# One transformer block on one core: attention turns ordered batch by batch, feed-forward weights quantised inside them, token tiles alone in front

## The chip, the cores and the metric

One core of one Trainium2 chip. The metric is the device time of one execution in microseconds; the median of three runs is given. Less is better.

## The reference

Two batches of 1024 tokens, width 512. The block is an embedding with a rank-16 addition, attention with 16 heads of 32, and a gated feed-forward layer whose weights and activations are rounded to fp8 values with one scale per row.

```python
h = weight[x] + 2.0 * (lora_A[x] @ lora_B)
# attention on layernorm(h): causal softmax(q k^T / sqrt(32)) v, then W_out
h = h + attn(layernorm(h), W_qkv, W_out)
# _qlinear: w_scale = max|W row| / 448; qw = fp8(W / w_scale)
#           y = qx * scale_x @ (qw * w_scale).T * scale
g, u = qlinear(x, w_gate), qlinear(x, w_up)     # 1408 rows of 512 each
t = silu(g) * u
h = h + qlinear(quantised t, w_down)            # 512 rows of 1408
```

## The kernel before

Every engine has its own queue of instructions, written out in a fixed order; they meet at semaphores. The program has three blocks, one after the other, with a barrier of all engines between them.

**prepare** (L149 to L561). Its loop `steps` goes over 26 row tiles of the feed-forward weights (4 of w_down with 1408 columns, 22 of w_gate and w_up with 512) and, beside them, over the 16 token tiles. For a weight tile VectorE takes the row maximum (L379), its scale and reciprocal, ScalarE scales the rows (L469), VectorE makes the rounding step and adds it (L397, L400, L403), GpSimd subtracts it (L341), TensorE transposes (L519), ScalarE copies out (L479). For a token tile GpSimd gathers embedding and low-rank rows (L322) and makes 1/sqrt (L329, L332), TensorE transposes the low-rank rows (L527) and multiplies (L531), VectorE adds (L411) and normalises (L414, L419, L425), TensorE transposes (L538), and the result is kept as a high and a low part in `xT` (L490, L430), all 2048 tokens of it.

**attend** (L564 to L1111). Eight turns, one for each group of four heads and each batch: group 0 batch 0, group 0 batch 1, group 1 batch 0 and so on. Turn i does the scores, exponentials and values of turn i beside the projections and row maxima of turn i+1. A turn has 12 steps of four slots, 48 in all; `turns` (L728) walks them on every engine, and in each slot first `attend_slot` and then the pieces of `AT` for the next turn:

- k projections ahead of slot 0, q at slots 0 and 1, v at slots 6 and 9, the transposes of v at 12 and 14 (L888, L901);
- in every second turn the transposes of the next group's attention weights at slots 15 to 18 (L895, ScalarE L994, VectorE L1061);
- from slot 19 on 48 score tiles for the row maxima (TensorE L911 and L914, VectorE L1070), with three PSUM banks `work` taken in turn by all pieces.

In the turn itself TensorE makes score tiles (L970, L973) into two buffers `scoresT`, ScalarE their exponentials (L1021), TensorE the values (L931) and the denominators (L943), GpSimd sums the exponentials (L687; in the last turn VectorE does) and normalises (L858). The next scores into a buffer of `scoresT` wait for the exponential that read it. SyncE and GpSimd issue the copies that stack q and k. The loads of the feed-forward weights into the place of `xT` are issued in turn 6.

**feed** (L1114 to L1498). Transposes of W_out (L1459, L1292), then for 16 token tiles the output projection (L1442), normalisation and quantisation, gate and up (L1453), the product and its quantisation, the down projection (L1482). In its steady state VectorE is never idle.

Of the kernel before, what the change touches and what calls it, by code (L numbers as in the profile page):

```python
# [22 lines left out]

# [38 lines left out]
SHIFT = 2.0 ** 20  # L62


def build(nc, x, tok_w, lora_a, lora_b, w_qkv, w_out, w_gate, w_up, w_down, up_idx, down_idx, out):
# [7 lines left out]
    with ExitStack() as top:  # L73
        identf = top.enter_context(nc.sbuf_tensor("identf", [P, P], F32))
        identb = top.enter_context(nc.sbuf_tensor("identb", [P, P], BF16))
        onesf = top.enter_context(nc.sbuf_tensor("onesf", [P, HD], F32))
        xT = top.enter_context(nc.sbuf_tensor("xT", [P, 2, KC, B * S], F32R))

        w_rows = top.enter_context(nc.sbuf_tensor("w_rows", [P, KC, D], F32))

        flat = xT[:, :, :, :].rearrange("p a k n -> p (a k n)").bitcast(F32)
        ends = [0]
        for words in (KC * I_FF, NI * D // 2, NF * P):
            ends.append(ends[-1] + words)
        wguT, wdT, srow = (flat[:, i:j] for i, j in zip(ends, ends[1:]))
        feed_weights = (wguT.bitcast(BF16).rearrange("p (k n) -> p k n", k=KC),
                        wdT.bitcast(BF16).rearrange("p (k n) -> p k n", k=NI),
                        srow, w_rows[:, :, :])
        half = I_FF // 2
        scales = wscale_dram.to_broadcast([P, NF * P])  # L90
        feed_loads = [(feed_weights[0], wguT_dram),
                      (feed_weights[1], wdT_dram.rearrange("(k p) n -> p k n", p=P)),
                      (srow[:, 0:D], scales[:, 0:D])]
        for k in range(2):
            for y in range(2):
                to, begin = D + (2 * k + y) * half, D + y * I_FF + k * half
                feed_loads.append((srow[:, to:to + half], scales[:, begin:begin + half]))
        feed_loads.append((feed_weights[3], w_out.rearrange("(t p) n -> p t n", p=P)))
        w_qkv_groups = w_qkv.rearrange("(y g p) n -> y g p n", y=3, p=P)
# [23 lines left out]
def later(n, k):  # L123

    return not isinstance(n, int) or n >= k


def prepare(nc, ctx, identf, identb, onesf, xT, w_rows, w_qkv, x, tok_w, lora_a, lora_b, w_gate,
            w_up, w_down, down_idx, h_dram, wguT_dram, wdT_dram, wscale_dram):

    sb, ps, sem = allocators(nc, ctx, "prep")
    SLOTS = 4
    AHEAD = 2
    EARLY = 8
    didx = sb("didx", [P, NI], I32)  # L140
# [1383 lines left out]
```

## Time and profile before

| | |
|---|---|
| median of 3 runs | 969.47 us (968.24 to 970.54) |
| profiled execution, own time | 967.15 us |
| its span, first to last instruction | 965.4 us |
| TensorE busy | 774.3 us (80%) |
| VectorE busy | 645.7 us (67%) |
| GpSimd busy | 511.2 us (53%) |
| ScalarE busy | 418.4 us (43%) |
| mean granted TensorE clock | 0.936 |

Busy times are of the profiled execution. A TensorE clock of 1.00 is 2.4 GHz, 0.50 is 1.2 GHz. Busy time is an average over stages with different limits, so the stages are looked at one by one. The difference between span and own time lies around the instructions.

### The profile page before, as it was taken

The page shows a single profiled execution, that of the slowest core. Times are in us where ns is not written, and L with a number is a line of the kernel's source. Part 1 is how long each engine was busy: PE and PEld are TensorE (multiplying, and loading weights), DVE is VectorE, ACT ScalarE, POOL GpSimd, SP SyncE. Part 2 cuts the span into 40 slices and gives each one's busy share as a digit, 9 for nine tenths or more (in the row PEclk, how much of TensorE's full clock was granted, in tenths as well). Part 3 has the DMA queues.
Part 4 walks back from the last instruction along what each step waited for, and adds up shares of the span by engine and source line. Part 5 has one row for each costly group of instructions (what it writes and reads, how often), then busy time and mean ns, then how long its engine had stood idle before and what let it go on. Part 6 is the DMA issues. An engine that isn't in the chain of part 4 may idle for free. (4 is left out here: it accounts for less than half of the span.)

```text
span 965.4 us, 12118 instructions
## 1 busy us (share of the span) xinstructions
PE 774.3 (80%) x4197; PEld 449.8 (47%) x4197; DVE 645.7 (67%) x1038; ACT 418.4 (43%) x613; POOL 511.2 (53%) x373
## 2 busy tenths in 40 slices
PE   2545545799989999999999998997948888998864
PEld 0222223566556466565564664654323444454431
DVE  3999995192572852845638538276625999999993
ACT  2333332102524524335354253453615677667753
POOL 3968865103575743947557468474101365565542
PEclk9999996858999999999999999998959899999996
DMA  6324552504205015032070230580032112110000
GB/s 199 87 89 138 158 181 77 131 1 112 54 13 142 1 46 142 12 93 51 14 175 1 64 93 12 142 296 24 7 102 77 34 66 66 55 44 23 22 22 34
DMA packets 43823, 74.74 MB, mean 77 GB/s; under 512 B 9453, under 2 KB 20871, under 8 KB 43639
## 3 DMA queue, kind: packets, MB, share of 16 engines
q1 hardware_dynamic: 38375, 59.85, 20.9%
q0 software_dynamic: 5392, 14.16, 5.8%
q8 instruction: 33, 0.54, 0.3%
q14 instruction: 23, 0.19, 0.1%
HBM read 31.63 MB, written 16.92 MB: 50 GB/s over the span
## 5 line engine op out<-in xcount | busy, mean ns | idle before, releaser
L687 POOL TENSOR_TENSOR attn_probs<-attn_probs 128x2048 f32<-128x2048 f32 (+3 forms) x70 | 227.4, 3248 | 104.2 <-PE attn_outT L931 70.5
L1070 DVE TENSOR_REDUCE attn_part_max<-attn_work 128x1 f32<-128x512 f32 (+3 forms) x384 | 191.9, 547 | 98.8 <-PE attn_work L914 76.3
L1021 ACT ACTIVATE attn_probs<-attn_scoresT 128x1024 f32<-128x1024 f32 (+1 forms) x192 | 151.2, 811 | 132.3 <-PE attn_scoresT L973 103.7
L911 PE MATMUL attn_work<-attn_k_stack,attn_q_stack 96*128 96x512 f32 (+3 forms) x384 | 145.4, 440 | 17.1 <-DVE attn_part_max L1070 8.3
L888 PE MATMUL attn_work<-xT,attn_w 128*128 128x512 f32 x576 | 148.2, 412 | 1.3 <-DVE attn_w L1061 1.3
L970 PE MATMUL attn_scoresT<-attn_q_stack,attn_k_stack 98*128 98x512 f32 (+3 forms) x384 | 125.1, 401 | 4.8 <-DMA attn_q_stack<-attn_max_rows 3.1
L888 PEld LDWEIGHTS attn_work<-xT,attn_w 128*128 128x128 f32 x576 | 111.1, 198 | 31.6 <-issue 8.9
L911 PEld LDWEIGHTS attn_work<-attn_k_stack,attn_q_stack 96*128 96x128 f32 x384 | 77.5, 210 | 78.5 <-issue 41.0
L1453 PE MATMUL feed_gu<-xT,feed_xT 128*128 128x352 bf16 x512 | 84.1, 319 | 25.2 <-DVE feed_gu_sb L1357 25.2
L931 PE MATMUL attn_outT<-attn_probs,attn_v 128*32 128x512 f32 (+3 forms) x768 | 85.5, 518 | 2.4 <-ACT attn_probs L1021 1.1
L970 PEld LDWEIGHTS attn_scoresT<-attn_q_stack,attn_k_stack 98*128 98x128 f32 x384 | 72.8, 200 | 27.1 <-ACT attn_probs L1021 11.1
L1453 PEld LDWEIGHTS feed_gu<-xT,feed_xT 128*128 128x128 bf16 x512 | 48.8, 99 | 58.6 <-DVE feed_gu_sb L1357 33.1
L1056 DVE TENSOR_TENSOR attn_qk<-attn_work,attn_qk 128x512 fp32r<-128x512 f32 x32 | 22.1, 692 | 79.0 <-ACT attn_qk L991 79.0
L531 PE MATMUL prep_lora<-prep_lb,prep_lrowT 16*128 16x512 f32 x32 | 33.1, 1135 | 46.4 <-ACT prep_lrowT L486 46.4
L991 ACT ACTIVATE attn_qk<-attn_work 128x512 fp32r<-128x512 f32 x32 | 19.1, 597 | 106.1 <-PE attn_work L888 106.1
L914 PE MATMUL attn_work<-attn_mask_keys,identb 128*128 128x128 bf16 x256 | 62.1, 245 | 0.0
L1442 PE MATMUL feed_proj<-feed_woT,feed_attn_in 128*128 128x512 f32 x128 | 60.4, 616 | 1.6 <-DVE feed_h L1372 0.9
L1098 DVE RECIPROCAL attn_rdenom<-attn_rdenom 128x128 f32<-128x128 f32 x64 | 57.1, 925 | 6.0 <-ACT attn_rdenom L1041 5.9
L849 POOL TENSOR_TENSOR attn_go<-onesf 128x1 f32<-128x1 f32 x8 | 1.5, 192 | 109.9 <-DVE attn_qk L1056 109.9
L973 PE MATMUL attn_scoresT<-attn_mask_queries,identb 128*128 128x128 bf16 x256 | 58.7, 235 | 0.0
L1357 DVE SCALAR_TENSOR_TENSOR feed_gu_sb<-feed_gu,feed_x_scale,xT 128x1408 f32<-128x1408 f32 x32 | 53.7, 1678 | 4.8 <-PE feed_gu L1453 4.8
L1482 PE MATMUL feed_down<-xT,feed_tT 128*128 128x512 bf16 x176 | 44.6, 406 | 5.4 <-ACT feed_tT L1299 5.4
(117 smaller groups left out, 1183.1 us busy)
## 6 DMA issues: line engine op xcount, KB each, us to landing
attn_q_stack<-attn_qk SPq DMA_DIRECT2D x96, 128.0 KB, 3.2
attn_k_stack<-attn_qk POOLq DMA_DIRECT2D x64, 128.0 KB, 4.7
h_scratch<-prep_hid SPq DMA_DIRECT2D x16, 256.0 KB, 2.0
attn_k_stack<-attn_qk SPq DMA_DIRECT2D x32, 128.0 KB, 3.9
attnT_scratch<-attn_attnT SPq DMA_DIRECT2D x16, 256.0 KB, 2.4
feed_attn_in<-attnT_scratch SPq DMA_DIRECT2D x16, 256.0 KB, 2.8
feed_h_in<-h_scratch SPq DMA_DIRECT2D x16, 256.0 KB, 3.1
out_dram<-feed_y SPq DMA_DIRECT2D x16, 256.0 KB, 2.0
```

The source lines that it names most:

```text
L687: eng.tensor_tensor(sums_at(s), sums_at(s), probs[:, PROBS_SLOT[s], :, 0:nq], ALU.add).then_inc(probs_added, 1)
L888: mm = pe.matmul(bank[:, :], w[:, y, wp, kc, :], xT[:, xp, kc, b * S + c * C:b * S + (c + 1) * C], start=(m == 0 and kc == 0), stop=(m == ...
L911: mm = pe.matmul(bank[:, 0:nk], q_stack[b][0:3 * HD, h, t * P:(t + 1) * P], k_stack[b][0:3 * HD, h, k0:k0 + nk], start=True, stop=not diag ...
L914: mm = pe.matmul(bank[:, nk - P:nk], identb[:, :], mask_keys[:, :], start=False, stop=True)
L931: mm = pe.matmul(outT[h * HD:(h + 1) * HD, q0 - c * C:q0 - c * C + nq], v[b][:, j, h * HD:(h + 1) * HD], probs[:, PROBS_SLOT[s], h, 0:nq], ...
L970: mm = pe.matmul(scoresT[hp][:, h2, 0:nq], k_stack[b][0:3 * HD + 2, h, j * P:(j + 1) * P], q_stack[b][0:3 * HD + 2, h, q0:q0 + nq], start= ...
L973: mm = pe.matmul(scoresT[hp][:, h2, 0:P], identb[:, :], mask_queries[:, :], start=False, stop=True)
L1021: act.activation(probs[:, PROBS_SLOT[s], hp * 2:hp * 2 + 2, 0:nq], scoresT[hp][:, :, 0:nq], ACT.Exp, scale=SM_SCALE).then_inc(probs_made, 1)
L1070: dve.tensor_reduce(part_max[:, k0 // C, h, t:t + 1], work[u][:, 0:nk], AX_X, ALU.max, negate=True).then_inc(work_free[u], 1)
L1098: dve.reciprocal(rdenom[:, cols], rdenom[:, cols]).then_inc(rdenom_made, 1)
L1442: mm = pe.matmul(proj[:, :], attn_in[:, u, k, :], woT[:, k, :], start=(k == 0), stop=(k == KC - 1))
L1453: mm = pe.matmul(gu[:, k, 0:GC], xT[:, m % 2, kc, :], wguT[:, kc, begin:begin + GC], start=(kc == 0), stop=(kc == KC - 1))
```

## The change

There is no block prepare any more; its work is in attend, whose queues are written from one table `ORDER` of pieces (turn, kind, number).

- **Front.** The first group's attention weights, then all 16 token tiles in one pipeline (`token_steps`), then the k and q projections of turn 0. Gathers run four tiles ahead. Tiles of batch 0 go to `xT`, which now holds 1024 tokens as high and low part; those of batch 1 go as float32 to `x_next`.
- **Turns.** Groups 0 to 3 of batch 0, then of batch 1. In turn 2, at slots 15 to 18, batch 1 is split from `x_next` into `xT` (`xh`: four ScalarE copies and four VectorE subtractions of 128x1024). The attention weights are transposed once for each group (turn 1's in the front, 2's and 3's in turns 0 and 1), stored to DRAM (1.5 MB a group), and loaded again for turns 4 to 7 (`wl`, issued at slot 15).
- **Feed-forward weights.** 19 units: 11 of 128x1024 (gate and up rows of one tile, gathered by GpSimd in permuted order) and 8 of 128x768 or 128x640 (halves of w_down tiles). Turns 0, 1 and 2 have three gathered units each (`ggg`), turns 3 and 4 two halves and a gathered one (`dg`), turns 5 and 6 two halves (`d`). A unit: `umax` (VectorE maximum, scale, reciprocal), `ubar` (ScalarE, in place, then its absolute value times 2^20), `uround` (two VectorE operations), `uturn` (8, 6 or 5 TensorE transposes into a `work` bank, a ScalarE copy to one staging row, a store to DRAM by SyncE). The units' rows have two buffers, grid and stage have one.
- **Last turn and feed.** The feed-forward weights and the first four tiles for the output projection are loaded in turn 7, and W_out is transposed there (slots 20 to 23). feed begins with the projection.

```diff
+    for plan in ("ggg", "ggg", "ggg", "dg", "dg", "d", "d"):
...
+    UNIT_AT = [{"load": -18, "max": 2, "bar": 4, "round": 7, "turn": 10},
+               {"load": -16, "max": 3, "bar": 9, "round": 12, "turn": 15},
+               {"load": 9, "max": 11, "bar": 14, "round": 16, "turn": 18}]
...
+    front += [(0, "w", c) for c in range(KC)]
+    front += list(token_steps(0, NT))
+    front += [(0, kind, c) for kind in "kq" for c in range(NC)]
...
+            if k >= 2:
+                pool.wait_ge(unit_rounded_made, k - 1)
+            for y, table in enumerate((w_gate, w_up)):
+                pool.indirect_dma_start(
+                    out=unit_rows[:, k % 2, y * D:(y + 1) * D], out_offset=None, in_=table,
...
+            elif kind == "ubar":
+                rows = unit_rows[:, c % 2, 0:unit_width(c)]
+                act.wait_ge(unit_rscale_made, scale_tiles(c + (UNITS[c][0] == "down" and UNITS[c][2] == 0)))
...
+                act.wait_ge(unit_bar_made, 2 * c + 2)
+                if c >= 1:
+                    act.wait_ge(unit_rounded_made, c)
...
+            if k >= 2:
+                j = k - 2
+                dve.wait_ge(work_made, NUMBER[None, "uturn", j] + 1)
...
+        for u in range(2):
+            dve.memset(k_stack[u][3 * HD:3 * HD + 2, :, :].bitcast(F32), 1.0).then_inc(ones_made, 1)
```

A negative load slot counts from the end of the turn before: slots 30 and 32.

What VectorE has between the q projections and the row maxima of a turn without attention weights, before (L1098 are the reciprocals of the denominators, L1056 the low parts of q, L1070 the maxima):

```order
L1098 RECIPROCAL attn_rdenom<-attn_rdenom 128x128 x4
L1056 TENSOR_TENSOR attn_qk<-attn_work2,attn_qk 128x512
L1056 TENSOR_TENSOR attn_qk<-attn_work0,attn_qk 128x512
L1070 TENSOR_REDUCE attn_part_max<-attn_work2 128x1
L1070 TENSOR_REDUCE attn_part_max<-attn_work0 128x1
```

and in turn 2 of the change (L1014 is the units' maximum, L1037 and L1043 the rounding, L1068 the low part of batch 1):

```order
L1051 TENSOR_TENSOR attn_qk<-attn_work2,attn_qk 128x512
L1014 TENSOR_REDUCE attn_row_max<-late 128x2
L1028 TENSOR_SCALAR attn_all_scales<-attn_row_max 128x2
L1030 RECIPROCAL attn_row_rscale<-attn_all_scales 128x2
L1014 TENSOR_REDUCE attn_row_max<-late 128x2
L1028 TENSOR_SCALAR attn_all_scales<-attn_row_max 128x2
L1030 RECIPROCAL attn_row_rscale<-attn_all_scales 128x2
L1037 SCALAR_TENSOR_TENSOR late<-late 128x1024
L1043 SCALAR_TENSOR_TENSOR late<-late 128x1024
L1014 TENSOR_REDUCE attn_row_max<-late 128x2
L1028 TENSOR_SCALAR attn_all_scales<-attn_row_max 128x2
L1030 RECIPROCAL attn_row_rscale<-attn_all_scales 128x2
```

Behind these come the roundings of the second unit, two pieces of L1068, those of the third unit and two more of L1068, and then the maxima. The third unit's maximum stands in the queue ahead of the second unit's rounding.

ScalarE at the same place, before (L1021 exponentials, L1001 and L1005 copies for v):

```order
L1021 ACTIVATE attn_probs<-attn_scoresT0 128x2x384
L1021 ACTIVATE attn_probs<-attn_scoresT1 128x2x384
L1001 ACTIVATE attn_qk<-attn_work1 128x512
L1021 ACTIVATE attn_probs<-attn_scoresT0 128x2x256
L1021 ACTIVATE attn_probs<-attn_scoresT1 128x2x256
L1001 ACTIVATE attn_qk<-attn_work2 128x512
```

and in turn 2 of the change (L951 exponentials, L904 and L912 `ubar`, L918 the copy of `uturn`, L879 a copy for v):

```order
L951 ACTIVATE attn_probs<-attn_scoresT0 128x2x384
L904 ACTIVATE late<-late,attn_row_rscale 128x512 x2
L912 ACTIVATE late<-late 128x1024
L951 ACTIVATE attn_probs<-attn_scoresT1 128x2x384
L879 ACTIVATE attn_qk<-attn_work0 128x512
L951 ACTIVATE attn_probs<-attn_scoresT0 128x2x256
L951 ACTIVATE attn_probs<-attn_scoresT1 128x2x256
L879 ACTIVATE attn_qk<-attn_work1 128x512
L904 ACTIVATE late<-late,attn_row_rscale 128x512 x2
L912 ACTIVATE late<-late 128x1024
L918 ACTIVATE w_rows<-attn_work2 128x1024
```

Three operations of a unit now stand between the two exponentials of step 1.

GpSimd in the same turn, before (L772 stacks k, L687 sums, L858 normalises) and, in the second fence, in the change (L461 stacks k, L395 sums, L649 normalises, L623 gathers the third unit):

```order
L849 TENSOR_TENSOR attn_go<-onesf 128x1
L772 DMA attn_k_stack1<-attn_qk 32x1024 x8
L687 TENSOR_TENSOR attn_probs<-attn_probs 128x4x384
L858 TENSOR_TENSOR attn_attnT<-attn_out_copy,attn_rdenom 128x512
L687 TENSOR_TENSOR attn_probs<-attn_probs 128x4x256
```

```order
L634 TENSOR_TENSOR attn_go<-attn_onesf 128x1
L461 DMA attn_k_stack1<-attn_qk 32x1024 x8
L395 TENSOR_TENSOR attn_probs<-attn_probs 128x4x384
L649 TENSOR_TENSOR attn_attnT<-attn_out_copy,attn_rdenom 128x512
L623 DMA late<-in_L0_ffn_w_gate_dram,attn_didx 128x512
L623 DMA late<-in_L0_ffn_w_up_dram,attn_didx 128x512
L395 TENSOR_TENSOR attn_probs<-attn_probs 128x4x256
```

The gather of the third unit stands behind one sum and one normalisation.

## Rows read from the trace of the kernel before

**Rows 1.** Windows: us, busy (x) of PE, PEld, DVE, ACT, POOL, clock, DMA, GB/s
```profile
192.00:220.00 28.00, 26.41 (x83) 16.73 (x82) 24.98 (x51) 0.00 (x0) 0.00 (x0) 0.50 0.00 1
414.40:475.40 61.00, 58.06 (x354) 35.43 (x354) 34.56 (x65) 25.43 (x36) 39.03 (x21) 1.00 0.25 62
475.40:540.70 65.30, 61.32 (x367) 37.37 (x367) 36.66 (x69) 26.90 (x40) 39.01 (x21) 0.97 0.28 70
662.70:715.00 52.30, 33.91 (x210) 14.24 (x210) 27.99 (x24) 21.96 (x30) 5.72 (x3) 0.78 0.05 16
```
**Rows 2.** Timeline of PE: start us, us, what; from the first weights to turn 0
```profile
161.04 2.95 PE L895 MATMUL attn_work<-identf,w_rows 128*128 128x128 f32 x12 [5.27 <-PEq L100]
165.25 18.91 PE L888 MATMUL attn_work<-xT,attn_w 128*128 128x512 f32 x72 [1.26 <-DVE attn_w L1061]
191.60 0.45 PE L911 MATMUL attn_work<-attn_k_stack,attn_q_stack 96*128 96x128 f32 x1 [4.61 <-issue]
219.59 0.58 PE L918 MATMUL attn_work<-identf,attn_neg_max_parts 128*32 128x128 f32 x2 [1.54 <-DVE attn_neg_max_parts L1083]
```
**Rows 3.** Chain that ended last, in order of time: feed's first two pieces
```profile
715.06 3.66 PE feed_gu L1459 x16
...
719.39 5.57 PE feed_proj L1442 x8
```
**Rows 4.** Timeline of POOL and PE in prepare, a token tile's operations
```profile
8.51 0.94 POOL L322 DMA_INDIRECT prep_lrow<-in_L_tok_lora_A_dram,prep_tok_ids  x1 [0.30 <-issue]
125.27 0.34 POOL L329 TENSOR_TENSOR prep_var_eps<-prep_mean_var,prep_eps 128x1 f32<-128x1 f32 x1 [1.46 <-DVE prep_mean_var L419]
128.94 1.27 POOL L341 TENSOR_TENSOR prep_rounded<-prep_scaled,prep_magic 128x512 bf16<-128x512 f32 x1
144.03 2.07 PE L531 MATMUL prep_lora<-prep_lb,prep_lrowT 16*128 16x512 f32 x2 [1.02 <-ACT prep_lrowT L486]
146.03 1.11 PE L538 MATMUL prep_turned<-identf,prep_xn 128*128 128x128 f32 x4
```
**Rows 5.** Timeline of DVE, ACT and POOL, turn 3, around slots 1 to 19
```profile
429.60 0.69 DVE L1056 TENSOR_TENSOR attn_qk<-attn_work,attn_qk 128x512 fp32r<-128x512 f32 x1 [2.76 <-ACT attn_qk L991]
442.79 0.62 DVE L1070 TENSOR_REDUCE attn_part_max<-attn_work 128x1 f32<-128x128 f32 x2 [12.50 <-PE attn_work L914]
...
429.51 1.51 ACT L1021 ACTIVATE attn_probs<-attn_scoresT 128x768 f32<-128x768 f32 x2
...
431.20 3.50 POOL L687 TENSOR_TENSOR attn_probs<-attn_probs 128x1536 f32<-128x1536 f32 x1 [4.47 <-PE attn_outT L931]
434.66 1.28 POOL L858 TENSOR_TENSOR attn_attnT<-attn_out_copy,attn_rdenom 128x512 f32<-128x512 f32 x1
```
**Rows 6.** Groups by line: nearest operations to a unit's, with busy us, mean ns
```profile
L1422 DVE TENSOR_REDUCE feed_t_max<-feed_t 128x1 f32<-128x1408 f32 x16 | 25.9, 1620 | 0.6
L1390 DVE SCALAR_TENSOR_TENSOR feed_t_bar<-feed_t_grid,feed_t_bar 128x1408 f32<-128x1408 f32 x16 | 25.9, 1616 | 4.2 <-ACT feed_t_grid L1308 4.2
L1343 ACT ACTIVATE feed_x_bar<-feed_centred,feed_x_rstep 128x512 f32<-128x512 f32 x16 | 11.6, 723 | 3.0 <-DVE feed_x_rstep L1413 3.0
L1308 ACT ACTIVATE feed_t_grid<-feed_t_bar 128x1408 f32<-128x1408 f32 x16 | 22.0, 1377 | 0.5
```
**Rows 7.** DMA issues: engine queue, KB each, median us from issue to landing
```profile
prep_emb<-in_L_tok_weight_dram,prep_tok_ids POOLq DMA_INDIRECT x16, 3.6
```
**Rows 8.** Timeline of DVE and POOL in feed, tile 2's product and its output rescaled
```profile
799.43 0.88 DVE L1419 TENSOR_TENSOR feed_t<-feed_gu_sb 128x704 f32<-128x704 f32 x1
...
799.52 1.93 POOL L1277 TENSOR_TENSOR feed_y<-feed_y_down,xT 128x512 f32<-128x512 f32 x1
```
**Rows 9.** Turn 7: PE timeline at a wait, and windows behind it
```profile
667.47 0.50 PE L970 MATMUL attn_scoresT<-attn_q_stack,attn_k_stack 98*128 98x512 f32 x1 [3.14 <-DMA attn_q_stack<-attn_max_rows]
...
669.00:672.00 3.00, 2.98 (x14) 1.70 (x16) 0.00 (x0) 2.31 (x3) 0.77 (x1) 0.50 0.23 87
...
675.00:678.00 3.00, 3.00 (x29) 1.70 (x29) 2.02 (x3) 1.96 (x4) 0.00 (x0) 0.94 0.00 0
```

More of the change, by code:

```diff
@@ L82, in build @@
[L82 to L99, printed above, removed]
+        def parts(words, *sizes):
+            ends = list(itertools.accumulate(sizes, initial=0))
+            assert ends[-1] <= 2 * KC * S
+            return [words[:, i:j] for i, j in zip(ends, ends[1:])]
@@ L656, in attend @@
-    AT = {weights: slots(weights) for weights in (False, True)}
+    LAST_SLOT = NS * SLOTS - 1
+    UNITS, UNITS_OF, UNIT_COLS = [], [], 0
+    CUT = 6 * P
+    PARTS = [(0, CUT), (CUT, I_FF)]
+    pairs, downs = iter(range(NI)), iter(range(KC))
+    for plan in ("ggg", "ggg", "ggg", "dg", "dg", "d", "d"):
+        first = len(UNITS)
+        for kind in plan:
+            if kind == "g":
+                UNITS.append(("gu", next(pairs), 0))
+            else:
+                n = next(downs)
+                UNITS += [("down", n, 0), ("down", n, 1)]
+        UNITS_OF.append(range(first, len(UNITS)))
@@ new lines, in scale_tiles, with token_steps @@
+    def scale_tiles(k):
+        return sum(1 for j in range(k + 1) if UNITS[j][0] == "gu" or UNITS[j][2] == 1)
+    ORDER = [[[] for _ in range(NS * SLOTS + 1)] for _ in range(TURNS + 1)]
+    def token_steps(begin, end):
+        for m in range(begin, end + 3):
+            if m == begin:
+                yield from ((None, "la", m), (None, "la", m + 1), (None, "lm", m))
+            if m + 2 < end:
+                yield None, "la", m + 2
+            if m + 1 < end:
+                yield None, "lm", m + 1
+            if begin <= m - 2 < end:
+                yield None, "tt", m - 2
+            if m < end:
+                yield None, "th", m
+                if m + EMBS < NT:
+                    yield None, "tg", m + EMBS
+            if begin <= m - 1 < end:
+                yield None, "tn", m - 1
+            if begin <= m - 3 < end and m - 3 < QT:
+                yield None, "tl", m - 3
@@ L658, in attend @@
+    for i in range(-1, TURNS):
+        plan_half(i)
     PROBS_SLOT = [0, 1, 2, 1, 2, 1, 0, 1, 0, 1, 0, 1]
@@ L920, in prepare, with values @@
             mm.then_inc(work_made, 1)
-        def values(i, b, s):
+        def values(i, s):
             c, j, q0, nq = STEPS[s]
-            if j == 0 and (later(i, 1) or c > 0):
+            if j == 0 and i + c > 0:
                 pe.wait_ge(out_copied, i * NC + c)
             if s == 0:
-                freed(pe, *(NUMBER[i, ("vt", k)] for k in range(NC)))
+                freed(pe, *(NUMBER[i, "vt", k] for k in range(NC)))
             pe.wait_ge(probs_made, i * 2 * NS + 2 * s + 2)
```

1184 lines of the change are left out of this document (585 added, 599 removed).

## The prediction

> **What bounds the kernel now.** First the windows by stage [rows 1]. In a turn without attention weights TensorE is busy for 58.1 of 61.0 us, and no other engine comes near. So a turn ends when TensorE has done its list; the four transposes of attention weights make 65.3 of 61.0. In the last 30 us of a turn VectorE's maxima are nearly as long. Second, VectorE's timeline inside a turn [rows 5]: between its last piece of q, which ends at 430.3, and the first maximum at 442.79 it stands idle for 12.5 us. That hole is where the units go. Third, PE's timeline at the start [rows 2]: the first projection starts at 165.25, the row maxima at 191.60, turn 0 at 219.6. All before 165.25 is prepare, the barrier and one group of weights. The row maxima ahead of turn 0 run at a clock of 0.50 for 28 us [rows 1], bound by VectorE. Fourth, the chain of waits [rows 3]: feed starts at 715.06 and its first projection at 719.39; from there to the end the chain is VectorE's and the change leaves it alone, 246 us.
>
> **The front.** In prepare a token tile shared its period with weight tiles. Alone it costs GpSimd the operations of [rows 4] from 125.27 to the start of the next one at 128.94, 3.7 us, two gathers among them. TensorE needs 2.07 + 1.11 us and the small transpose, 3.5 us. VectorE has four passes over 512 columns at about 0.7 us and a small one, 2.9 us. The engines work on different tiles, so the slowest sets the period: I take 3.8 us, for 16 tiles 61 us. Ahead of it GpSimd issues four pairs of gathers, the first ones at 4.5 and each pair 2.5 us (0.94 of it in the row, with its twin and the gaps), then copies the identity that TensorE waits for: 14.8. Attention weights take 161.04 to 165.25, 4.2 us [rows 2], the first low-rank pair 3 us: 22. With 1 us of drain the projections start at 84 where they started at 165.25: **-81.2**. The lower end is a period of 3.3 (the work without gaps), the upper one 5.0 (GpSimd's operations stretched by VectorE): -89 and -61. Turn 1's weights fall into the wait for the stacks ahead of 191.60, which is 4.6 us [rows 2]; without that cover they cost 4.2, with it **+1**.
>
> **A turn with three units.** I lay the new queues over turn 3 of before. Durations by the nearest rows [rows 6]: a maximum of 1024 columns is 1620 x 1024/1408 = 1.18 us, with scale and reciprocal 1.5; a rounding pass 1.2, two of them 2.5; `ubar` two copies of 0.72 and 1377 x 1024/1408 = 1.0, together 2.4; the staging copy 1.0; eight transposes on TensorE 0.8 to 1.0.
> - VectorE makes the first maximum from 430.3 to 431.9. ScalarE stands in `ubar` since the first exponential of step 1 and leaves it at 434.4. The second exponential of step 1 began at 430.3 before [rows 5]; now it ends at 435.2. The next scores into that buffer were due at 434.3: +0.9. Behind them the first unit's transposes: +0.8.
> - GpSimd's sum waits for that exponential: 435.2 to 438.7 (3.50), normalising 1.28 [rows 5], then the pair of gathers, issued by 442.5. A gather lands 3.6 us after its issue begins [rows 7]: 445.
> - The third maximum stands ahead of the second unit's rounding. So VectorE, idle since 437, waits until 445, ends the maximum at 446.5 and the rounding at 449. TensorE reaches the second unit's transposes near 443 and waits 6 us. ScalarE then ends the third unit's grid at 450, VectorE its rounding at 452.6, TensorE its transposes at 453.6. The first row maximum's scores start there, where they started at 442.25: **+11.5**, and nothing later has slack for it (26.4 of 28 and 58.1 of 61 us are busy).
> - Such a wait costs the clock as well. In turn 7 a wait of 3.14 us is followed by 0.50 from 669 to 675 and 0.94 after [rows 9]. Six us at half clock are at most 3 us of TensorE's work; part runs beside VectorE, so +1.5.
> - GpSimd's hold on a shared path adds 1. A multiplication of 128x512, which is 1.28 us alone [rows 5], takes 1.93 when it starts inside a VectorE operation with two SBUF inputs [rows 8]: it starts to move only when that one ends, 0.66 us later. The two roundings of the first unit meet the 3.50 us sum.
>
> Together **+14**, 75 us. Turns 0 and 1 have attention weights too, 4 us as before: **79 each**. Turn 2 has the split of batch 1: four copies of 1.0 and four subtractions of 1.2 in the same queues, +5: **80**. Turns 3 and 4 (`dg`) have narrower first units but the same late gather: +13, **74 each**. Turns 5 and 6 have no gather, only two halves: exponential 0.8, transposes 1.1, rest 1.1: **64 each**. Sum 79+79+80+74+74+64+64 = 514. Before, turn 0 to the end of turn 6 took 662.7 - 220 = 442.7 [rows 1, 2]: **+71.3**. Bounds: if everything but TensorE's transposes were hidden, 3 us for three units, the sum is 453 (+11); if a stalled turn grew by 22 us (all of the third unit serial, low clock for long), 557 (+114).
>
> Two pairs of gathers of 2.6 us for the next turn stand between GpSimd's long sums at slots 30 and 32. GpSimd has 39.0 of 61 us busy; the exponentials wait for the sum two steps back and arrived 2 to 3 us after it, so the 5 us are absorbed but for a little. I cost them at nothing; without that cover it is 2 us in three turns. The stores and reloads of weights (1.5 MB) have half a turn each: nothing.
>
> **The rest.** Four transposes of W_out and their copies in turn 7, 3.7 us of work where TensorE is busy for 33.9 of 52.3: **+2.5** (0 to 5). feed's own transposes go: 719.39 - 715.06 = **-4.3**.
>
> **The sum.** -81.2 + 1 + 71.3 + 2.5 - 4.3 = -10.7. The profiled execution took 967.15, which gives 956.5; the median lies 2.3 above it, so **959** against 969.5. A measurement here tells 0.2%, 2 us, from no change.
>
> **The rivals.**
> - *The units fit.* The gather lands before VectorE needs it, or ScalarE's blocking costs less; then a turn with three units grows by 8, giving 73, 73, 72, 69, 69, 63, 62 = 481, +38: **926**. For it: the hole of 12.5 us and ScalarE's 25.4 of 61. Against it: the queue order.
> - *The clock stays down.* After each wait TensorE enters the row maxima at 1.2 GHz and stays, as it did for 28 us with 26.4 us busy [rows 1]. Each us at half clock costs up to half a us. From 22 us low in each of the five turns with gathers, 5 us more a turn, it is +25: **984**, slower than before; it decides from 2.1 us a turn. Against it: with projections and values in between it recovered in 6 us [rows 9].
> - *VectorE and GpSimd shut each other out.* [Rows 8] show 0.66 us of blocking at one operation. If both directions hold, each unit rounding that meets one of GpSimd's sums waits up to its whole 3.50 us [rows 5]; at 2 us a turn beyond the 1 in the sum it is +14: **973**. Against it: the sums at the second and third unit are mostly over by then. "SBUF — State Buffer" of the Trainium skill, section "SBUF: two separate sides", has the rule: a VectorE operation with two SBUF inputs and a GpSimd one that reads SBUF exclude each other for whole instructions. The trace agrees in the direction where GpSimd comes second.
> - *The front is not as short as it looks.* The loop through four engines and the gathers runs at 5.1 us a tile, +21: **980**.
>
> **How the numbers follow.** Forecast 0.42 (own range 945 to 975), the units fit 0.25, the clock 0.15, the shared path 0.08, the front 0.10. Left out by 925 to 985 are the far ends of the first, second and last rival and a turn growth towards its bounds. Faster than 967.5: two thirds of the forecast's chance (0.28), all of the first rival's (0.25), a sixth of the others' (0.05), 0.58; within 0.2%: 0.09; slower: 0.33.
>
> **What would show it.** In the profile after: first projection at about 84; the three-unit turns near 79 us; in each a TensorE wait at the unit transposes of 5 to 7 us put down to VectorE's rounding, and before it VectorE waiting for a gather; clock windows of 0.50 behind it; feed 246 us from its first projection. It is wrong if the row maxima follow the v transposes without a wait, or if the projections start after 95.

## The result and the profile after

| | before | predicted | after |
|---|---|---|---|
| median | 968.86 us (4 runs beside it) | 959 (925 to 985) | 997.07 us (992.99 to 999.46) |
| profiled execution: own time, span | 967.15, 965.4 | 956.5 | 995.16, 993.4 |
| start of the program to the first projection | 165.25 | 84 | 76.80 |
| first projection to turn 0 | 54.3 | 55.3 | 57.8 |
| turns 0 to 6 | 443.1 | 514 | 557.4 |
| turn 7 to feed's first projection | 56.7 | 54.9 | 54.7 |
| feed from there | 246.0 | 246 | 246.7 |
| mean granted clock | 0.936 | | 0.864 (0.888 to 0.897 in the other three executions) |

The ratio to the kernel before is 1.0285 (95% interval 1.0243 to 1.0327): slower. The forecast and its range were wrong, and so was its sign. Measured, the sum is -88.5 + 3.4 + 114.3 - 1.9 + 0.7 = +28.0 on 967.15. The front gave 7 us more than forecast, the stretch from there to turn 0 took 2 us more, and the turns 43 us more.

The timelines of PE and POOL at the start, which answer to [rows 2, 4]: L740 is the projection, L789 opens turn 0, L610 is the first GpSimd operation of a token tile.

```profile
14.46 2.95 PE L747 MATMUL attn_work<-identf,w_rows 128*128 128x128 f32 x12 [14.46 <-POOL identb L669]
76.80 17.99 PE L740 MATMUL attn_work<-xT,attn_w 128*128 128x512 f32 x72
134.58 0.58 PE L789 MATMUL attn_work<-identf,attn_neg_max_parts 128*32 128x128 f32 x2 [1.54 <-DVE attn_neg_max_parts L1094]
```

```profile
24.73 0.20 POOL L610 TENSOR_TENSOR attn_var_eps<-attn_mean_var,attn_eps 128x1 f32<-128x1 f32 x1
...
28.04 0.20 POOL L610 TENSOR_TENSOR attn_var_eps<-attn_mean_var,attn_eps 128x1 f32<-128x1 f32 x1
```

GpSimd waits for nothing between these two rows, so it sets the period, 3.3 us here and 3.3 to 3.5 for most tiles, with one interval of 5.5 us around a wait for a gather. The forecast had taken 3.8 and given 3.3 as the lower bound. Now VectorE and GpSimd in turn 1, which starts at 216.81, and TensorE's waits for the units' transposes there:

```profile
239.37 1.22 DVE L1037 SCALAR_TENSOR_TENSOR late<-late 128x1024 f32<-128x1024 f32 x1 [0.95 <-ACT late L912]
240.63 4.41 DVE L1043 SCALAR_TENSOR_TENSOR late<-late 128x1024 bf16<-128x1024 f32 x1
252.01 1.22 DVE L1014 TENSOR_REDUCE attn_row_max<-late 128x2 f32<-128x1024 f32 x1 [6.96 <-DMA late<-in_L_ffn_w_up_dram,attn_didx]
...
254.79 1.22 DVE L1043 SCALAR_TENSOR_TENSOR late<-late 128x1024 bf16<-128x1024 f32 x1
```

```profile
240.19 3.77 POOL L395 TENSOR_TENSOR attn_probs<-attn_probs 128x1536 f32<-128x1536 f32 x1 [8.45 <-ACT attn_probs L951]
243.93 2.25 POOL L649 TENSOR_TENSOR attn_attnT<-attn_out_copy,attn_rdenom 128x512 f32<-128x512 f32 x1
246.34 1.06 POOL L623 DMA_INDIRECT late<-in_L_ffn_w_gate_dram,attn_didx  x1 [0.16 <-issue]
247.71 0.97 POOL L623 DMA_INDIRECT late<-in_L_ffn_w_up_dram,attn_didx  x1 [0.30 <-issue]
```

```profile
256.16 1.01 PE L777 MATMUL attn_work<-identb,late 128*128 128x128 bf16 x8 [7.74 <-DVE late L1043]
...
344.82 1.01 PE L777 MATMUL attn_work<-identb,late 128*128 128x128 bf16 x8 [11.23 <-DVE late L1043]
...
583.31 0.44 PE L777 MATMUL attn_work<-identb,late 128*128 128x128 bf16 x5 [3.15 <-DVE late L1043]
```

The second rounding of the first unit (L1043) takes 4.41 us where the same operation takes 1.22 at 254.79: it starts 0.44 us behind GpSimd's sum and ends 1.1 us behind the sum's end at 243.96. The normalising multiplication is then stretched in its turn, from 1.28 to 2.25 us. Then come the gathers, and VectorE waits for them until 252.0. The last fence has TensorE's wait at the second unit in turns 1, 2 and 5. The wait in turn 5 (583.31) has no gather before it. For all 19 units the page puts 66.6 us of TensorE's idle time down to L1043.

Windows of turns 3 and 5 in two parts each, up to the first row maximum's scores and from there to the end; they answer to [rows 1]:

```profile
390.78:434.51 43.73, 31.34 (x185) 21.32 (x186) 19.43 (x24) 19.65 (x29) 15.27 (x15) 0.88 0.50 136
434.51:470.40 35.89, 33.06 (x192) 17.74 (x189) 28.08 (x55) 13.67 (x17) 26.58 (x8) 0.91 0.12 35
551.78:585.62 33.84, 29.81 (x178) 19.92 (x178) 18.49 (x19) 16.56 (x26) 13.68 (x13) 0.98 0.59 155
585.62:622.60 36.98, 34.14 (x193) 18.06 (x189) 28.07 (x55) 13.33 (x17) 26.54 (x8) 0.88 0.11 32
```

and the start of the second part in turn 5, in steps of 3 us:

```profile
586.00:589.00 3.00, 3.00 (x11) 2.08 (x11) 1.48 (x4) 1.64 (x3) 0.00 (x0) 0.50 0.95 273
589.00:592.00 3.00, 3.00 (x13) 1.01 (x11) 1.38 (x3) 1.21 (x2) 0.00 (x0) 0.50 0.02 7
592.00:595.00 3.00, 3.00 (x16) 1.07 (x13) 1.02 (x2) 0.07 (x1) 2.64 (x1) 0.60 0.00 0
595.00:598.00 3.00, 3.00 (x20) 1.60 (x19) 2.65 (x5) 2.56 (x3) 1.95 (x2) 1.00 0.00 0
```

Before, the two parts of a turn without weights took 27.8 and 33.2 us (414.42 to 442.25, and to 475.43), at a clock of 1.00 in both. After, even the turns without a gather need 33.8 and 37.0. After the wait of 3.15 us TensorE stands at 1.2 GHz (0.50) from 584.2 to 594.4, some 10 us, with no gap in its work (7 us in turn 6, behind a wait of the same length), and the row maxima, which hardly wait for anything, are 3 to 4 us longer.

### The profile page after: what moved, and what is told of

It reads as the page before. It is cut to its first block and busy times, and to the rows that moved or that the text cites. A ratio compares the mean times of both kernels' runs of the same rounds, so it can differ in the third digit from the quotient of the medians.

```text
span 993.4 us, 11746 instructions
## 1 busy us (share of the span) xinstructions
PE 794.5 (80%) x4197; PEld 460.0 (46%) x4197; DVE 660.6 (67%) x971; ACT 435.5 (44%) x607; POOL 470.2 (47%) x356
## 5 line engine op out<-in xcount | busy, mean ns | idle before, releaser
L395 POOL TENSOR_TENSOR attn_probs<-attn_probs 128x2048 f32<-128x2048 f32 (+3 forms) x70 | 229.1, 3272 | 184.9 <-PE attn_outT L802 112.6
L951 ACT ACTIVATE attn_probs<-attn_scoresT 128x1024 f32<-128x1024 f32 (+1 forms) x192 | 151.6, 811 | 136.8 <-PE attn_scoresT L848 86.5
L764 PE MATMUL attn_work<-attn_k_stack,attn_q_stack 96*128 96x512 f32 (+3 forms) x384 | 152.9, 461 | 16.8 <-DVE attn_part_max L1081 8.4
L740 PE MATMUL attn_work<-xT,attn_w 128*128 128x512 f32 x576 | 152.1, 419 | 0.0
L845 PE MATMUL attn_scoresT<-attn_q_stack,attn_k_stack 98*128 98x512 f32 (+3 forms) x384 | 137.4, 434 | 7.8 <-ACT attn_probs L951 5.6
L740 PEld LDWEIGHTS attn_work<-xT,attn_w 128*128 128x128 f32 x576 | 112.6, 201 | 32.2 <-issue 7.6
L764 PEld LDWEIGHTS attn_work<-attn_k_stack,attn_q_stack 96*128 96x128 f32 x384 | 83.4, 226 | 82.6 <-issue 49.1
L1451 PE MATMUL feed_gu<-late,feed_xT 128*128 128x352 bf16 x512 | 84.1, 319 | 24.8 <-DVE feed_gu_sb L1353 24.8
L802 PE MATMUL attn_outT<-attn_probs,attn_v 128*32 128x512 f32 (+3 forms) x768 | 90.0, 544 | 1.4 <-ACT attn_probs L951 1.2
L845 PEld LDWEIGHTS attn_scoresT<-attn_q_stack,attn_k_stack 98*128 98x128 f32 x384 | 79.0, 218 | 25.1 <-ACT attn_probs L951 14.2
L1451 PEld LDWEIGHTS feed_gu<-late,feed_xT 128*128 128x128 bf16 x512 | 48.9, 99 | 58.1 <-DVE feed_gu_sb L1353 32.7
L1440 PE MATMUL feed_proj<-late,xT 128*128 128x512 f32 x128 | 61.1, 622 | 16.2 <-PEq L96 15.4
L777 PE MATMUL attn_work<-identb,late 128*128 128x128 bf16 x132 | 13.8, 262 | 66.6 <-DVE late L1043 66.6
```

Of the source, the lines that this page charges most:

```text
L395: eng.tensor_tensor(sums_at(s), sums_at(s), probs[:, PROBS_SLOT[s], :, 0:nq], ALU.add).then_inc(probs_added, 1)
L740: mm = pe.matmul(bank[:, :], w[:, y, wp, kc, :], xT[:, xp, kc, c * C:(c + 1) * C], start=(m == 0 and kc == 0), stop=(m == 2 and kc == KC - 1))
L764: mm = pe.matmul(bank[:, 0:nk], q_stack[u][0:3 * HD, h, t * P:(t + 1) * P], k_stack[u][0:3 * HD, h, k0:k0 + nk], start=True, stop=not diag ...
L802: mm = pe.matmul(outT[h * HD:(h + 1) * HD, q0 - c * C:q0 - c * C + nq], v[i % 2][:, j, h * HD:(h + 1) * HD], probs[:, PROBS_SLOT[s], h, 0: ...
L845: mm = pe.matmul(scoresT[hp][:, h2, 0:nq], k_stack[u][0:3 * HD + 2, h, j * P:(j + 1) * P], q_stack[u][0:3 * HD + 2, h, q0:q0 + nq], start= ...
L951: act.activation(probs[:, PROBS_SLOT[s], hp * 2:hp * 2 + 2, 0:nq], scoresT[hp][:, :, 0:nq], ACT.Exp, scale=SM_SCALE).then_inc(probs_made, 1)
```

## The experiments

All are the changed kernel with the edit shown; ratios are to the kernel before. Lengths of the turns, from L789 to the next L789 (its line differs by a few between kernels), in us, each from one profiled execution:

```
                    turn 0     1     2     3     4     5     6    sum   median
before                65.4  62.6  66.8  61.0  65.3  61.0  61.0  443.1    968.9
forecast              79    79    80    74    74    64    64    514      959
after                 82.2  85.6  88.3  79.6  81.4  70.8  69.4  557.4    997.1
1 no units            64.5  67.1  69.0  61.3  61.4  61.3  61.7  446.3    891.0
2 no sum of step 1    79.1  83.9  80.5  75.3  75.2  65.9  66.0  525.8    967.9
3 maximum behind      81.5  83.2  88.2  80.1  81.6  70.8  69.4  554.7    997.0
4 reload later        78.4  85.6  83.7  75.7  78.0  70.8  69.4  541.5    984.2
5 gather ahead        82.2  85.0  83.7  77.4  75.6  70.8  69.4  544.0    981.7
6 loads early         77.2  83.7  85.7  79.7  81.6  70.8  69.4  548.1    988.9
7 no units, a wait    64.1  65.7  70.2  68.7  70.9  68.9  70.9  479.5    916.1
8 units at the head   69.1  68.6  73.7  63.7  65.1  63.4  63.6  467.0    904.2
9 and batch 1 spread  67.4  70.5  65.5  62.9  64.3  63.5  62.0  456.1    895.2
10 head alone         72.1  72.2  74.3  63.7  65.2  63.4  63.6  474.3    914.4
```

Turn 0 differs by 3.8 us between the change and experiment 4, which is the same up to there, so single figures of it carry little.

**1. No units.** The stages of a unit are not put into the table; the stores keep their slots.

```diff
                 for stage, slot in at.items():
-                    place = half if slot >= 0 else ORDER[i]
+                    if stage != "turn":
+                        continue
+                    stage, place = "store", half
```

> Left out: the 19 units. No rows of gate, up or down are loaded, scaled, rounded or transposed in the turns; only the stores of the staging row stay at their places, and the feed-forward layer works on constants. Everything else of the change stays: the front, the order of the turns, the split of batch 1, the stores and reloads of the attention weights. Theory (the units make all of the growth of the turns, their low clock included): turns of 61 us, 65 where attention weights are transposed, 63 in turn 2, together 438 in place of 557, row maxima of 33 to 34 us at a clock of 1.00; 995 - 119 = 876 us. Rival (part of the growth is the new order's own, reloads and stores that lower the pace, row maxima at a low clock as they stand at 36 to 39 us now): 7 x 3 us more, 897 us or above.

Measured: 890.95 us (889.5 to 893.43), ratio 0.9204 (0.9156 to 0.9252). The turns take 446.3 us, near the 438 of the theory, and turns 3 to 6 have row maxima of 33.2 us. The median misses 876, since turns 0 to 2 are 8 us above it and feed takes 254.5 us in place of 246.7. Why feed is longer is open: the constants alone do not make it so, as experiment 7 has the same ones and takes 245.4. So the units cost 557.4 - 446.3 = 111 us of turns, and in turns 3 to 6 neither the new order nor the stores and reloads bring the row maxima to 36 us.

There is a cost ahead of turn 0 too. TensorE's wait for the stacks, in the change and here:

```profile
106.61 0.45 PE L764 MATMUL attn_work<-attn_k_stack,attn_q_stack 96*128 96x128 f32 x1 [7.63 <-issue]
```

```profile
102.48 0.30 PE L766 MATMUL attn_work<-attn_k_stack,attn_q_stack 96*128 96x128 f32 x1 [2.89 <-issue]
```

From the first projection to turn 0 the change takes 57.8 us and this kernel 52.6 (experiment 7, also without units, 53.0). The two pairs of gathers for turn 0's units, which the change issues from 89.96 on while the stacks are copied, are the units' only work there: 5 us, which the 111 do not contain.

**2. GpSimd's sum of step 1 on one element.**

```diff
+        if s == 1:
+            one = sums_at(s)[:, 0:1, 0:1]
+            eng.tensor_tensor(one, one, probs[:, PROBS_SLOT[s], 0:1, 0:1], ALU.add).then_inc(probs_added, 1)
+            return
```

> Left out: GpSimd's sum of step 1 of each turn is one element in place of 128x1536. Theory of the shared path (VectorE's rounding and GpSimd's sum shut each other out for the whole of an operation, 3.2 us in each of the seven turns): the first unit's second rounding takes 1.2 us (0.9 in the turns with halves) in place of 4.4 and 4.15; the wait of 3.15 us ahead of the second unit's transposes in the two turns without a gather falls below 1 us and with it the low clock, row maxima of 33 to 34 us there, such a turn 64 us in place of 70; in the five turns with a gather it is issued 4.7 us sooner and the wait is that much shorter; sum -6 x 2 - 5 x 5 = -37, 958 us. Rival (queue order alone, a sum that only stands ahead of the gather): the roundings keep their times, the two turns without a gather keep theirs, five turns win 3.7 us, 977 us.

Measured: 967.94 us (ten executions, 956.55 to 970.93), ratio 0.9959 (0.9922 to 0.9995), 29 us less than the change and halfway between the two forecasts. Turns 5 and 6, which have no gather, tell the theories apart: they fell from 70.8 and 69.4 to 65.9 and 66.0. The timelines of DVE and PE in turn 5 (L1047 is the second rounding, L781 the transposes), and the window of its row maxima:

```profile
552.25 2.07 DVE L1047 SCALAR_TENSOR_TENSOR late<-late 128x768 bf16<-128x768 f32 x1
...
559.52 0.44 PE L781 MATMUL attn_work<-identb,late 128*128 128x128 bf16 x5 [0.46 <-DVE late L1047]
```

```profile
561.24:595.34 34.10, 30.47 (x192) 16.40 (x189) 27.87 (x55) 14.62 (x19) 26.52 (x8) 1.00 0.20 75
```

The rounding of 4.15 us takes 2.07 and not 0.9, since the normalising multiplication now stands where the sum stood. The wait of 3.15 us became 0.46, and the row maxima run at a clock of 1.00 in 34.1 us. These two turns have no gather for the sum to stand ahead of, and queue order alone forecast no gain in them: the shared path is real, and worth 4.9 and 3.4 us there, the clock behind it included.

**3. The third maximum behind the second rounding.**

```diff
-               {"load": 9, "max": 11, "bar": 14, "round": 16, "turn": 18}]
+               {"load": 9, "max": 12, "bar": 14, "round": 16, "turn": 18}]
```

> The third unit's maximum stands behind the second unit's rounding in VectorE's queue. Theory of the prediction (the order is what makes TensorE wait at the second unit): the wait ahead of the second unit's transposes falls from 6 to 11 us to under 3, a wait of 3 to 6 us comes up ahead of the third unit's, and the row maxima begin 3 us sooner in each of the five turns, -15, 980 us. Rival (the gather's landing decides, and the wait only moves to the third unit): 993 to 997 us, with the same low clock behind it.

Measured: 997.01 us (992.2 to 999.79), ratio 1.0281 (1.0219 to 1.0343), as the rival said. TensorE at the second and third unit of turn 3, which had waited 10.93 and 0.57 us:

```profile
418.81 0.44 PE L777 MATMUL attn_work<-identb,late 128*128 128x128 bf16 x5 [0.21 <-DVE late L1043]
433.86 1.01 PE L777 MATMUL attn_work<-identb,late 128*128 128x128 bf16 x8 [13.27 <-DVE late L1043]
```

The wait moved from the second unit to the third, and the two together are 13.5 us where they were 11.5. Only turn 1 gained, 2.4 us. The place at which TensorE waited was the queue's doing; that it waited was the gather's.

**4. The reload at slot 24.**

```diff
-                half[W_SLOT].append((ahead + 1, "wl", 0))
+                half[24].append((ahead + 1, "wl", 0))
```

> The reload of the attention weights is issued at slot 24 in place of 15. Theory (in turns 2, 3 and 4 the reload of 1.5 MB, issued within 1 us of the third unit's gather, delays its landing from 4.3 to 7.5 us after the issue): VectorE's wait for the gather falls in turns 2, 3 and 4 from 10.1 and 10.5 us to about 7, TensorE's at the second unit from 11 to 8, 3 turns x 3.2 = -10, 985 us. Rival (the gather's landing is late for another reason, GpSimd's own sums behind it): the waits stay, 995 us.

Measured: 984.24 us (979.88 to 984.73), ratio 1.016 (1.0109 to 1.0211), 12.8 less than the change. In the change SyncE issues the reload of turn 2 at 333.72 and GpSimd the second half of the gather at 333.21; VectorE has it at 340.67, 7.5 us later:

```profile
340.67 1.22 DVE L1014 TENSOR_REDUCE attn_row_max<-late 128x2 f32<-128x1024 f32 x1 [10.12 <-DMA late<-in_L_ffn_w_up_dram,attn_didx]
```

With the reload moved it is issued at 329.13 and there at 333.50:

```profile
333.50 1.22 DVE L1014 TENSOR_REDUCE attn_row_max<-late 128x2 f32<-128x1024 f32 x1 [7.03 <-DMA late<-in_L_ffn_w_up_dram,attn_didx]
```

4.4 us, as in turn 1, which has no reload. Turns 2, 3 and 4 gave 4.7, 3.9 and 3.4 us. "DMA: Bandwidth & Descriptors" of the Trainium skill, section "Queues, rings and completion order", says that a DMA engine takes packets from its queues in turn. The trace fits that, without showing the order of the packets: with a transfer of 1.5 MB in flight the small one lands 3.1 us later.

**5. The gather ahead of the sum of step 1.**

```diff
-               {"load": 9, "max": 11, "bar": 14, "round": 16, "turn": 18}]
+               {"load": 5, "max": 11, "bar": 14, "round": 16, "turn": 18}]
```

> The third unit's gather stands ahead of GpSimd's sum of step 1 (slot 5 in place of 9). Theory (the gather's place in GpSimd's queue sets its landing, and the sum's meeting with the rounding its length): in the five turns with a gather the first unit's second rounding takes 1.2 us in place of 4.4, the gather is issued 4 us sooner, TensorE's wait at the second unit is 3 to 4 us shorter, 5 x 4 = -20, 975 us; the two turns without a gather stay at 70 us. Rival (exponentials wait for the sums, which now start 2 to 3 us later): TensorE's waits for L951 grow by as much, 995 us.

Measured: 981.67 us (979.83 to 986.54), ratio 1.01 (1.0056 to 1.0145), 15 less where 20 was expected. The rounding is back at 1.22 us and the gather 3.2 us sooner. But in turn 1 the sums of steps 2 and 3 now meet what comes behind it:

```profile
250.92 1.55 DVE L1028 TENSOR_SCALAR attn_all_scales<-attn_row_max 128x2 f32<-128x2 f32 x1
252.50 0.17 DVE L1030 RECIPROCAL attn_row_rscale<-attn_all_scales 128x2 f32<-128x2 f32 x1
252.58 2.27 DVE L1037 SCALAR_TENSOR_TENSOR late<-late 128x1024 f32<-128x1024 f32 x1
```

1.4 and 1.05 us of the 3.2 are lost again, and turns 0 and 1 gained nothing. The gain, 12.7 us, is in turns 2 to 4, where the gather is now there before the reload is issued (in turn 2 from 329.56 to 333.47, and 336.32).

**6. The loads of the next turn at slots 17 and 20.**

```diff
-    UNIT_AT = [{"load": -18, "max": 2, "bar": 4, "round": 7, "turn": 10},
-               {"load": -16, "max": 3, "bar": 9, "round": 12, "turn": 15},
+    UNIT_AT = [{"load": -31, "max": 2, "bar": 4, "round": 7, "turn": 10},
+               {"load": -28, "max": 3, "bar": 9, "round": 12, "turn": 15},
```

> The loads of the next turn's first two units stand at slots 17 and 20 in place of 30 and 32, where GpSimd has no sum. Theory (the two pairs of gathers, 5 us of GpSimd's time, make its last sums late, and the last of them shuts out VectorE's small operations behind the row maxima): in turns 0 and 1 the wait for L1094 falls from 4.2 to 1.5 us and the row maxima from 38.7 to 36.5 us, in all -5, 990 us. Rival (the prediction's term, the gathers there cost nothing): 993 to 997 us.

Measured: 988.91 us (986.63 to 989.31), ratio 1.0182 (1.0139 to 1.0226), 8 less than the change, as the theory had it. VectorE's first operation behind the row maxima, grouped by line, in the change and here:

```profile
L1088 DVE TENSOR_TENSOR attn_neg_max<-attn_part_max 128x32 f32<-128x32 f32 x8 | 6.9, 863 | 0.3
```

```profile
L1088 DVE TENSOR_TENSOR attn_neg_max<-attn_part_max 128x32 f32<-128x32 f32 x8 | 3.4, 425 | 0.3
```

At the end of turns 0 and 1 of the change it took 2.17 and 2.24 us in place of 0.46, since the four gathers had pushed GpSimd's last sums onto it, and TensorE's wait there was 4.2 us in place of 1.5. All of that is gone here, 5.3 us. The longer wait had lowered the clock as well. Behind it, at the start of turn 2 (302.44 in the change, 296.39 here), in the change and here:

```profile
302.90:306.00 3.10, 3.10 (x15) 2.19 (x15) 0.50 (x2) 0.60 (x1) 0.00 (x0) 0.50 0.05 11
```

```profile
297.00:300.00 3.00, 3.00 (x21) 2.42 (x14) 0.28 (x1) 0.60 (x1) 0.00 (x0) 1.00 0.05 11
```

Turn 2 is 2.6 us shorter, 2.3 of them ahead of TensorE's next wait. Turn 0's other 2 us may be its own scatter.

**7. No units, but one wait.** Experiment 1 with five VectorE fills of 128x1024 in turns 3 to 6, for which TensorE waits at slot 18.

```diff
+            if i >= 3:
+                half[18].append((ahead, "stall", i - 3))
...
+            if kind == "stall":
+                pe.wait_ge(stall_made, 5 * c + 5)
+                return
```

> The kernel without units (left out as before), and in turns 3 to 6 TensorE waits at slot 18 for five VectorE fills of 128x1024, one after the other, which start when the transposes of v are made. Theory (a wait of some us ahead of the row maxima brings the clock down to 0.50 for 8 to 9 us behind it, whatever it waits for): with a wait of 2 to 4 us the row maxima take 36 to 37 us in place of 33.2, so each of the four turns grows by the wait and 3 us more; 891 + 4 x 6 = 915 us. Rival (the low clock comes with the many short gaps of a turn with units, not with the one wait): the row maxima stay at 33.2 us and the turns grow by the wait alone, 903 us.

Measured: 916.12 us (913.29 to 917.98), ratio 0.9438 (0.9394 to 0.9482), 25 above experiment 1. The turns are 33 us longer, and feed is 9 shorter, which is no doing of the waits. TensorE waits 4.73 us in turn 3; the windows behind it:

```profile
363.00:366.00 3.00, 3.00 (x11) 1.99 (x11) 1.60 (x4) 1.45 (x2) 0.00 (x0) 0.50 0.05 12
366.00:369.00 3.00, 3.00 (x14) 1.10 (x13) 1.25 (x3) 1.09 (x2) 0.00 (x0) 0.56 0.00 0
369.00:372.00 3.00, 3.00 (x18) 1.58 (x19) 1.96 (x4) 1.10 (x2) 2.93 (x1) 1.00 0.05 8
```

The row maxima of these four turns take 35.8, 36.4, 36.0 and 36.4 us, against 33.2 to 33.4 without the wait, and a turn grows by 8.4 us on average: 4.7 of waiting and 3.7 more. So one wait of this length ahead of the row maxima is enough for the low clock; nothing else of a unit is in this kernel.

**8. Units at the head of the turn.** Maxima, scaling and rounding go where GpSimd has nothing to do and VectorE waits for the projections; experiments 4 and 6 are in it.

```diff
+    UNIT_AT = [{"load": -31, "turn": 0},
+               {"load": -28, "round": 0, "turn": 8},
+               {"max": 1, "bar": 5, "round": 7, "turn": 16}]
...
+            a, b = UNITS_OF[i][:2]
+            k0, k1 = half[-1]
+            half[-1] = [(None, "umax", a), (None, "umax", b), (None, "ubar", a), (None, "uround", a),
+                        *((None, "uload", k) for k in UNITS_OF[i][2:]), k0, (None, "ubar", b), k1]
```

> The units at the head of a turn: maxima of the first two, scaling and rounding of the first ahead of the k projections' copies, the third unit's gather right behind it (GpSimd is idle there for 8 us), the second unit's rounding between the two copies of q, the third's maximum behind them; loads at slots 17 and 20, the reload at 24. Theory (the growth is waits for late work, shared path, colliding transfers and the clock behind the waits, not the work itself): no wait above 1 us at a unit's transposes, row maxima at 33 to 35 us, turns of 68, 71, 75, 66, 66, 64, 64 = 474 in place of 557, 912 us. Rival (the engines' work for the units is what costs): each turn stays within 5 us of its present length, 960 us or above.

Measured: 904.23 us (901.21 to 909.16), ratio 0.9299 (0.9256 to 0.9341): 93 us below the change and faster than the kernel before. All 19 units' work is done, and TensorE waits for none of it. Its transposes by line, and turn 4 in two parts:

```profile
L781 PE MATMUL attn_work<-identb,late 128*128 128x128 bf16 x132 | 10.6, 220 | 0.0
```

```profile
409.56:441.15 31.59, 30.97 (x186) 20.94 (x186) 19.26 (x24) 18.62 (x29) 14.69 (x15) 0.95 0.59 139
441.15:474.66 33.51, 30.36 (x192) 16.41 (x189) 27.88 (x55) 14.05 (x18) 26.54 (x8) 1.00 0.24 85
```

So the work itself is worth at most 467.0 - 446.3 = 21 us, and the other 90 of the 111 were waits and what hung on them. Turn 7 took 58.9 us to feed's first projection here, 4 more than in the change, some 17 us of it at a clock of 0.50 where the change has 7.

**9. The split of batch 1 spread.** To experiment 8:

```diff
-                for c in range(KC):
-                    half[W_SLOT + c].append((None, "xh", c))
+                for c, slot in enumerate((9, 12, 14, 22)):
+                    half[slot].append((None, "xh", c))
...
+            half[0][1:1] = [(None, "umax", k) for k in UNITS_OF[i][2:]]
```

> The units at the head of a turn as before, and two more moves: the four pieces that split batch 1 stand at slots 9, 12, 14 and 22 in place of 15 to 18, and the third unit's maximum at slot 0, ahead of the second unit's rounding, where no sum of GpSimd runs. Theory (in turn 2 the four pieces stand in front of the first maxima, TensorE waits 3.7 us for them and runs at 0.50 behind it): that wait falls below 1 us, the row maxima of turn 2 from 41.5 to 36 us, turn 2 from 73.7 to 68; the maximum's scaling takes 0.2 us in place of 3.3 and moves nothing on TensorE; 904 - 6 = 898 us. Rival (ScalarE's copies delay the exponentials wherever they stand): turn 2 stays above 72 us, 904 us.

Measured: 895.19 us (894.75 to 900.18), ratio 0.9258 (0.9229 to 0.9287), the fastest. Turn 2 fell from 73.7 to 65.5 us, its row maxima from 41.5 to 35.9. The two profiled executions (909.16 and 894.75 us) are 14.4 us apart, and 4 of these are turn 7's, which took 54.7 us again; the medians are 9.0 apart. Turns 3 and 4, in which only the moved maximum differs, are 0.8 us shorter each.

**10. The head alone.** Experiment 8 with loads and reload at the slots of the change; the edit is against experiment 8.

```diff
-    UNIT_AT = [{"load": -31, "turn": 0},
-               {"load": -28, "round": 0, "turn": 8},
+    UNIT_AT = [{"load": -18, "turn": 0},
+               {"load": -16, "round": 0, "turn": 8},
...
-                half[24].append((ahead + 1, "wl", 0))
+                half[W_SLOT].append((ahead + 1, "wl", 0))
```

> The units at the head of a turn, with the loads of the next turn's units back at slots 30 and 32 and the reload back at slot 15, as in the change. Theory: the third unit's gather now lands 15 us ahead of the reload, so the reload costs nothing, and the late gathers cost turns 0 and 1 what they cost in the change, 5 us together, with L1088's and L1094's operations at 2.2 and 1.1 us again; 904 + 5 = 909 us. Rival (the terms add as they did one by one, 8 for the loads and 12 for the reload): 924 us.

Measured: 914.35 us (912.99 to 917.63), ratio 0.9434 (0.9418 to 0.945), 10 above experiment 8, between the theory's 909 and the rival's 924 and nearer to the first. Turns 3 to 6 are the same to 0.1 us, so the reload costs nothing there once the gather lands ahead of it; turns 0 and 1 are 3.0 and 3.6 longer, 5 in the theory, and the front is 1.1, turn 2 0.6 longer. Terms that were 12 and 8 us one by one are not a property of the reload or the loads, but of what waits for them.

## Why the prediction was wrong

- **The front**: right in its mechanism, 7 us too cautious. In the stretch that the period was taken from [rows 4], GpSimd's L329 and the operation behind it take 0.34 and 0.77 us, and alone 0.20 and 0.57; the 3.7 us found there were then taken as 3.8. From the first projection to turn 0 it took 3.4 us more, not 1: turn 1's weights did fall into the wait, but the units' gathers beside the stacks' copies were costed at nothing (5 us, experiment 1).
- **Turns without units**: 440 in the forecast (7 x 61, two groups of weights, the split), 446.3 in experiment 1. The split in turn 2 cost 8, not 5.
- **The units**: the step that failed. It priced them at 14 + 14 + 14 + 13 + 13 + 3 + 3 = 74 us; they cost 111, and with them the turns grew by 114, as much as the upper bound. The course of a turn was foreseen, with VectorE's wait for the gather and TensorE's at the second unit, but four prices were off:
  - The reloads were costed at nothing; they delay the gather by 3.1 us or more in turns 2 to 4, 12 us (experiment 4). Without a reload the gather lands 4.3 us from its second issue, where 3.6 was taken [rows 7].
  - The clock was costed at 1.5 us in five turns. Row maxima of 35.9, 36.3, 37.0 and 36.1 in turns 3 to 6 against 33.2 make it 3.1; taken for all seven, 7 x 3.1 - 7.5 = 14 us (experiment 7 for the cause).
  - The gathers at slots 30 and 32 were costed at nothing, with the exponentials as the only ones that wait for GpSimd. The ones that do are VectorE's small operations at the end of a turn: 5 us, and 2 more for the clock behind them (experiment 6).
  - The shared path was costed at 1 us from one blocked GpSimd operation [rows 8]. VectorE is blocked too, 3.2 us a turn, in the turns without a gather as well, which were given 3 us in all; some 4 us there beyond the clock (experiment 2).

  Together these are 37 us, as much as was missed. In turns with a gather they overlap, so the split is an estimate and the agreement proves nothing; the experiments alone do not add up to it.
- **"The third maximum stands ahead of the second unit's rounding. So ... TensorE waits"**: right as a description, wrong as the cause. Experiment 3 removed the order and gained nothing in the median.
- **The rivals**: the time fell beyond all of them, as two came true together. The clock (984) was right that a wait costs more than its length, wrong that TensorE stays low through the row maxima: it is back after 6 to 10 us. The shared path (973, chance 0.08) was right in both directions and priced at 2 us a turn. "SBUF — State Buffer" of the Trainium skill, section "SBUF: two separate sides", says that the operation which starts first has the pair for its whole length; this trace agrees both ways, 4.41 us against 1.22 for VectorE and 2.25 against 1.28 for GpSimd. The rounding's meeting with a 3.5 us sum was laid out in the prediction and charged with 1 us. The units did not fit (926), and the front's 5.1 us a tile (980) did not come: it was 3.3.
- **Last turn, feed**: -1.9 for -1.8, 246.7 for 246.

## What to carry to other kernels

When work is moved into holes of one engine, look at what the *other* engines do at that moment: here the hole of 12.5 us on VectorE lay beside GpSimd's sums and ahead of TensorE's longest stage, and the hole at the head of the turn beside an idle GpSimd; the same work cost 111 us in the one and 28 in the other (experiment 10), 21 with the transfers moved as well. Price a TensorE wait with the slow clock that can follow it (4.7 us cost 8.4, and 3.15 us were enough to bring the clock down), and a transfer on which someone waits with the bulk transfers issued beside it. Swapping two instructions in a queue shows in one run whether the order makes the wait or only chooses its place.

## What the runs showed of the hardware

- A VectorE operation on 2 columns can be held up by a GpSimd sum for all its length. In turn 4 of experiment 8, VectorE and GpSimd:

```profile
428.68 3.27 DVE L1032 TENSOR_SCALAR attn_all_scales<-attn_row_max 128x2 f32<-128x2 f32 x1
431.99 0.17 DVE L1034 RECIPROCAL attn_row_rscale<-attn_all_scales 128x2 f32<-128x2 f32 x1
```

```profile
428.44 3.48 POOL L399 TENSOR_TENSOR attn_probs<-attn_probs 128x1536 f32<-128x1536 f32 x1 [4.89 <-PE attn_outT L806]
```

It has one input from SBUF and takes 0.15 to 0.17 us elsewhere. The rule of "SBUF — State Buffer" of the Trainium skill, section "SBUF: two separate sides", counts some VectorE operations with one input as well. A maximum (1.22 us, inside GpSimd's operations in experiment 5) and the fills of experiment 7 (0.91 us, the first of them beside a sum) kept their times.
- TensorE was busy without a gap behind a wait of 3.15 us and still stood at 0.50, for 10 us in turn 5 and 7 in turn 6; behind 4.73 us (experiment 7) it was 6 to 8.
- The two waits at the start of turn 7 (1.5 and 2.1 us, the same in both kernels) left the clock at 0.82 over the ten microseconds from 700 in the change, and at 0.50 over those from 609.6 in experiment 8. What decides there is open; it is worth 4 us. Experiments 2, 3, 5 and 10 have the longer turn 7 (58.9 to 59.3 us), experiments 4, 6 and 9 the shorter one (54.7 to 55.0).
